# A state-space scan with its warm tokens summed into the initial state, and two products moved to VectorE

## The diff under test

The recurrence over the warm tokens is opened up: the state at the end of them is the sum of each injection times the exponential of A times the steps still to come. So a reversed running sum of the steps (`tails`) takes the place of the steps in the warm part, ScalarE's exponential of it gives the factor of each warm token, and VectorE multiplies and accumulates (`reduce`). The scan then runs over 580 tokens from that initial state. VectorE takes over from GpSimd the injection of the first 216 tokens (`early`, both halves in one instruction) and the upright product. ScalarE's first decays wait for `tail_ok` of their half, not for `du_ok`.

```diff
+EARLY = 216
 STATES = 3
...
-        delta = carve3(HALVES, L)
+        steps = carve3(HALVES, L)
+        delta_w = carve3(HALVES, WARM)
+        start = carve3(2, HALVES)
...
-        hst = [carve3(HALVES, L) for _ in range(STATES)]
+        hst_all = carve(STATES * HALVES * LIVE)
+        hst = [hst_all[:, k * HALVES * LIVE:(k + 1) * HALVES * LIVE].rearrange("p (a n) -> p a n", a=HALVES)
+               for k in range(STATES)]
...
             for G in range(ROWS_B, NS):
-                if G == ROWS_B:
-                    sp.wait_ge(s["dbu_ok"], HALVES)
-                else:
+                sp.wait_ge(s["dbu_ok"], HALVES + G - ROWS_B)
+                if G > ROWS_B:
                     sp.wait_ge(s["dbp_ok"], HALVES * (G - ROWS_B))
                 b_load(G)
...
-                act.activation(decay(m), delta[:, m, :], ACT.Exp, scale=A[:, m, G:G + 1]).then_inc(s["da_ok"], 1)
+                act.activation(decay(m), steps[:, m, :], ACT.Exp, scale=A[:, m, G:G + 1]).then_inc(s["da_ok"], 1)
...
-            act.wait_ge(s["du_ok"], HALVES)
             for m in range(HALVES):
+                act.wait_ge(s["tail_ok"], m + 1)
                 decays(0, m)
...
-                own.done(dve.scalar_tensor_tensor(d, banks(2 - 2 * m), 0.0, t, ALU.max, ALU.add))
+                raw = banks(2 - 2 * m)
+                dve.scalar_tensor_tensor(delta_w[:, m, :], raw[:, 0:WARM], 0.0, t[:, 0:WARM], ALU.max, ALU.add)
+                own.done(dve.scalar_tensor_tensor(steps[:, m, WARM:], raw[:, WARM:], 0.0, t[:, WARM:], ALU.max, ALU.add))
+
+            def tails(m):
+
+                last = WARM - 1
+                dve.memset(steps[:, m, last:WARM], 0.0)
+                dve.tensor_tensor_scan(steps[:, m, last - 1::-1], epsv[:, 1:2].broadcast_to([P, last]),
+                                       delta_w[:, m, last:0:-1], 0.0, ALU.mult, ALU.add).then_inc(s["tail_ok"], 1)
...
+            def early(G):
+
+                dve.wait_ge(b_in[G % ROWS_B], 16 * (G // ROWS_B + 1))
+                if G == 2:
+                    dve.wait_ge(s["y_acc"], 1)
+                row = B_row[G % ROWS_B][:, 0:EARLY].unsqueeze(1).broadcast_to([P, HALVES, EARLY])
+                dve.tensor_tensor(dBu[G % 3][:, :, 0:EARLY], du[:, :, 0:EARLY], row, ALU.mult).then_inc(s["dbu_ok"], 1)
+
+            def reduce(G, m):
+
+                dve.wait_ge(s["dbu_ok"], HALVES + G)
                 if G:
                     dve.wait_ge(s["dbp_ok"], HALVES * (G - 1) + m + 1)
-                else:
-                    dve.wait_ge(s["dbu_ok"], m + 1)
                 dve.wait_ge(s["da_ok"], HALVES * G + m + 1)
+                warm = dBu[G % 3][:, m, 0:WARM]
+                return own.done(dve.scalar_tensor_tensor(warm, decay(m)[:, 0:WARM], 1.0, warm, ALU.mult, ALU.mult,
+                                                         accum_out=start[:, G % 2, m:m + 1]))
+
+            def scan(G, m, summed):
+
+                own.wait(summed)
                 if G >= STATES:
                     dve.wait_ge(s["ht_ps"], T_PAIRS * (G - STATES + 1))
-                    dve.wait_ge(s["hc_ok"], G - STATES + 1)
-                dve.tensor_tensor_scan(hst[G % STATES][:, m, :], decay(m), dBu[G % 3][:, m, :], 0.0, ALU.mult, ALU.add)\
-                    .then_inc(s["h_ok"], 1)
-
+                dve.tensor_tensor_scan(hst[G % STATES][:, m, :], decay(m)[:, WARM:], dBu[G % 3][:, m, WARM:],
+                                       start[:, G % 2, m:m + 1], ALU.mult, ALU.add).then_inc(s["h_ok"], 1)
+
+            def upright_outputs(G):
+
+                dve.wait_ge(s["h_ok"], HALVES * (G + 1))
+                if G >= 2:
+                    dve.wait_ge(s["y_up"], G - 1)
+                row = C_up[:, G, :].unsqueeze(1).broadcast_to([P, HALVES, UPRIGHT])
+                dve.tensor_tensor(up_C[G % 2], hst[G % STATES][:, :, 0:UPRIGHT], row, ALU.mult).then_inc(s["hc_ok"], 1)
+
+            early(1)
             for G in range(NS):
-                for m in range(HALVES):
-                    scan(G, m)
+                summed = reduce(G, 0)
+                if G + 2 < NS:
+                    early(G + 2)
+                scan(G, 0, summed)
+                summed = reduce(G, 1)
+                if G == 1:
+                    dve.wait_ge(s["c_in"], 16)
+                if G:
+                    upright_outputs(G - 1)
+                scan(G, 1, summed)
+            upright_outputs(NS - 1)
...
                     if G >= 3:
                         pool.wait_ge(s["h_ok"], HALVES * (G - 3) + m + 1)
-                    pool.tensor_tensor(dBu[G % 3][:, m, :], du[:, m, :], B_row[G % ROWS_B], ALU.mult)\
+                    pool.tensor_tensor(dBu[G % 3][:, m, EARLY:], du[:, m, EARLY:], B_row[G % ROWS_B][:, EARLY:], ALU.mult)\
                         .then_inc(s["dbp_ok"], 1)
-
-            def upright_outputs(G):
...
-            pool.wait_ge(s["c_in"], 16)
-            for G in range(NS):
-                upright_outputs(G)
-                if G + 3 < NS:
-                    inject(G + 3)
+            for G in range(3, NS):
+                inject(G)
```

More of the change, by code:

```diff
@@ L118, in done, with wait @@
         self.k += 1
-    def wait(self):
-        self.eng.wait_ge(self.sem, self.k)
+        return self.k
+    def wait(self, k=None):
+        self.eng.wait_ge(self.sem, self.k if k is None else k)
 FFN_IN_ATTN = {7: [("wo", 0, 0)], 8: [("dev", 0, 0)], 9: [("var", 0, 0)], 11: [("norm", 0, 0)]}
@@ L229, in adaln_block @@
         u = carve3(HALVES, L)
-        delta = carve3(HALVES, L)
+        steps = carve3(HALVES, L)
+        delta_w = carve3(HALVES, WARM)
+        start = carve3(2, HALVES)
         du = carve3(HALVES, L)
         dBu = [carve3(HALVES, L) for _ in range(2)] + [u]
-        hst = [carve3(HALVES, L) for _ in range(STATES)]
+        hst_all = carve(STATES * HALVES * LIVE)
+        hst = [hst_all[:, k * HALVES * LIVE:(k + 1) * HALVES * LIVE].rearrange("p (a n) -> p a n", a=HALVES)
+               for k in range(STATES)]
         bc = carve(L)
-        wmod_s = hst[0].rearrange("p a n -> p (a n)")[:, 0:6 * D]
-        convw = hst[0].rearrange("p a n -> p (a n)")[:, 6 * D:6 * D + P * TAPS]
+        wmod_s = hst_all[:, 0:6 * D]
+        convw = hst_all[:, 6 * D:6 * D + P * TAPS]
         dtr = lnB[0:RANK + 1, :]
-        spY, spL, spT = dBu[0], dBu[1], hst[1]
+        spY, spL = dBu[0], dBu[1]
+        spT = hst_all[:, 6 * D + P * TAPS:6 * D + P * TAPS + HALVES * L].rearrange("p (a n) -> p a n", a=HALVES)
         LN_TILES = ((P, TILES), (P, TILES), (WIN, CWIN))
@@ L294, in adaln_block @@
             dtr_ps dtr_ok bc_ps bc_ok b_out c_out c_in dt_ps sp_abs sp_y series_ok sp_ok du_ok
-            ct_ps ct_ok dbu_ok dbp_ok da_ok h_ok hc_ok y_acc ht_ps ht_ok yt_acc y_up silu_z gated gated_t back_ps gated_up
+            ct_ps ct_ok dbu_ok dbp_ok tail_ok da_ok h_ok hc_ok y_acc ht_ps ht_ok yt_acc y_up silu_z gated gated_t back_ps gated_up
             mix_ps x1_ok batch_ok
@@ L519, in turn_pair @@
                     for m in range(HALVES):
-                        tokens = slice(T0 + (2 * k + b) * P, T0 + (2 * k + b + 1) * P)
+                        tokens = slice(UPRIGHT + (2 * k + b) * P, UPRIGHT + (2 * k + b + 1) * P)
                         mm = pe.transpose(bank[:, b * DI + m * P:b * DI + (m + 1) * P], hst[G % STATES][:, m, tokens],
@@ L1078, in step_sizes @@
             def step_sizes(m):
-                t, d = spT[:, m, :], delta[:, m, :]
+                t = spT[:, m, :]
                 dve.wait_ge(s["sp_ok"], m + 1)
@@ L1086, in step_sizes @@
                 own.wait()
-                own.done(dve.scalar_tensor_tensor(d, banks(2 - 2 * m), 0.0, t, ALU.max, ALU.add))
+                raw = banks(2 - 2 * m)
[6 more added lines that the diff above has]
+                                       delta_w[:, m, last:0:-1], 0.0, ALU.mult, ALU.add).then_inc(s["tail_ok"], 1)
             def step_inputs(m):
-                d = delta[:, m, :]
-                dve.scalar_tensor_tensor(du[:, m, 0:OFF], d[:, 0:OFF], at["flag"], u[:, m, 0:OFF], ALU.mult, ALU.mult)
-                dve.tensor_tensor(du[:, m, OFF:], d[:, OFF:], u[:, m, OFF:], ALU.mult).then_inc(s["du_ok"], 1)
+                for d, first, last in ((delta_w[:, m, :], 0, WARM), (steps[:, m, WARM:OFF], WARM, OFF)):
+                    dve.scalar_tensor_tensor(du[:, m, first:last], d, at["flag"], u[:, m, first:last], ALU.mult, ALU.mult)
+                dve.tensor_tensor(du[:, m, OFF:], steps[:, m, OFF:], u[:, m, OFF:], ALU.mult).then_inc(s["du_ok"], 1)
             series(0)
             own.wait()
[L1097 to L1102, removed]
+            for m in range(HALVES):
+                step_sizes(m)
+                own.wait()
+                tails(m)
+                step_inputs(m)
             dve.wait_ge(s["du_ok"], HALVES)
@@ L1108, in _ @@
                 dve.tensor_tensor(dBu[0][:, m, :], du[:, m, :], B_row[0], ALU.mult).then_inc(s["dbu_ok"], 1)
-            def scan(G, m):
+            def early(G):
```

(1 more changed line is left out.)

## What the kernel has to compute

```python
u = silu(conv(xn @ W_in) + conv_b)            # 256 channels, 1024 tokens
delta = softplus(dt_r @ W_dt + b_dt)
A = -exp(A_log)                               # 256 channels x 64 states

def step(h, inputs):
    d_t, B_t, C_t, u_t = inputs
    dA = exp(d_t[:, :, None] * A)
    h = h * dA + (d_t * u_t)[:, :, None] * B_t[:, None, :]
    y_t = einsum('bdn,bn->bd', h, C_t)
    return (h, y_t)
```

## The kernel as it stood

| | us |
|---|---|
| median of 3 runs | 583.82 |
| profiled execution, its own time | 580.69 |
| span of its slowest core | 578.9 |
| VectorE busy | 446.7 (77%) |
| GpSimd busy | 402.2 (69%) |
| TensorE busy | 420.2 (73%) |
| ScalarE busy | 341.8 (59%) |

### Its profile

One profiled execution on the slowest core, in us unless ns is written; L12 is line 12 of the kernel. 1 busy time (PEld: TensorE's weight loads), 2 busy tenths in 40 slices (PEclk: granted clock), 3 DMA queues, 4 the chain that ended last, 5 costly groups with the idle time before them and its releaser, 6 DMA issues. The chain is left out here.

```text
span 578.9 us, 6444 instructions; the slowest of 8 cores (572.8 to 578.9 us)
## 1 busy us (share of the span) xinstructions
PE 420.2 (73%) x1998; PEld 271.4 (47%) x1998; DVE 446.7 (77%) x466; ACT 341.8 (59%) x616; POOL 402.2 (69%) x269
## 2 busy tenths in 40 slices
PE   5997356666666666666666666668997999997996
PEld 3734233333333333333333333336864977656973
DVE  1665988888998888888889988883678856587843
ACT  2127257777777777777777777773266752535841
POOL 1333599999999999999999999985343322352310
PEclk9899569999999999999999999999798899997998
DMA  6701643222233322333232223200511000030000
GB/s 171 221 1 52 267 145 106 90 96 110 109 110 110 107 94 92 107 109 110 109 106 102 87 105 110 72 1 1 201 33 41 0 1 2 0 74 0 1 2 21
DMA packets 15960, 47.43 MB, mean 82 GB/s; under 512 B 2147, under 2 KB 4886, under 8 KB 15542
## 3 DMA queue, kind: packets, MB, share of 16 engines
q1 hardware_dynamic: 15670, 46.56, 23.9%
q0 software_dynamic: 256, 0.46, 0.5%
HBM read 44.80 MB, written 0.57 MB: 78 GB/s over the span
## 5 line engine op out<-in xcount | busy, mean ns | idle before, releaser
L1120 DVE TENSOR_TENSOR_SCAN arena<-ps,arena 128x1024 f32<-128x1024 f32 x128 | 286.1, 2277 | 33.1 <-issue 23.6
L1394 POOL TENSOR_TENSOR arena<-arena 128x1024 f32<-128x1024 f32 x126 | 301.7, 2463 | 6.3 <-DVE arena L1093 6.3
L521 PE MATMUL ps<-ident,arena 128*128 128x128 f32 x512 | 83.4, 286 | 117.0 <-DVE arena L1120 117.0
L814 ACT ACTIVATE arena<-ps,arena 128x256 f32<-128x256 f32 x256 | 107.2, 473 | 87.7 <-PE ps L521 87.6
L804 ACT ACTIVATE ps<-arena 128x1024 f32<-128x1024 f32 x128 | 144.1, 1126 | 12.9 <-DVE arena L1093 8.3
L521 PEld LDWEIGHTS ps<-ident,arena 128*128 128x128 f32 x512 | 55.1, 143 | 175.8 <-DVE arena L1120 169.0
L528 PE MATMUL ps<-arena,ident 128*128 128x512 f32 x256 | 132.6, 600 | 0.1
L1445 POOL TENSOR_TENSOR arena<-arena 128x512 f32<-128x512 f32 x18 | 19.3, 1074 | 44.4 <-DVE arena L1247 41.4
L528 PEld LDWEIGHTS ps<-arena,ident 128*128 128x128 f32 x256 | 39.1, 193 | 0.9 <-ACT arena L814 0.9
L534 PEld LDWEIGHTS ps<-arena,ident 128*128 128x128 f32 x128 | 23.8, 191 | 33.5 <-issue 24.6
L1403 POOL TENSOR_TENSOR arena<-arena 128x136 f32<-128x136 f32 x64 | 36.5, 573 | 3.2 <-DVE arena L1120 3.2
(11 more groups left out here) (195 smaller groups left out, 589.0 us busy)
## 6 DMA issues: line engine op xcount, KB each, us to landing
arena<-b_rows SPq DMA_DIRECT2D x64, 512.0 KB, 3.7
arena<-c_rows SPq DMA_DIRECT2D x1, 2176.0 KB, 13.1
arena<-arena SPq DMA_DIRECT2D x4, 512.0 KB, 5.6
first_weights<-in_k_tables SPq DMA_DIRECT2D x1, 1280.0 KB
arena<-in_k_tables SPq DMA_DIRECT2D x1, 1280.0 KB
first_weights<-in_ffn_wqkv SPq DMA_DIRECT2D x1, 768.0 KB
arena<-in_ffn_wqkv SPq DMA_DIRECT2D x1, 768.0 KB
xT<-in_x SPq DMA_DIRECT2D x1, 512.0 KB, 5.7
```

The source lines that it names most:

```text
L521: mm = pe.transpose(bank[:, b * DI + m * P:b * DI + (m + 1) * P], hst[G % STATES][:, m, tokens], ident[:])
L814: o = act.activation(turned_C[n % TURNS][:, b * DI:(b + 1) * DI], bank[:, b * DI:(b + 1) * DI], ACT.Copy, scale=C_cols[:, 2 * k + b, G:G + 1])
L1120: dve.tensor_tensor_scan(hst[G % STATES][:, m, :], decay(m), dBu[G % 3][:, m, :], 0.0, ALU.mult, ALU.add)\
L1394: pool.tensor_tensor(dBu[G % 3][:, m, :], du[:, m, :], B_row[G % ROWS_B], ALU.mult)\
```

## Measured

The edit cost 24.9% of the run time.

| | before | after |
|---|---|---|
| median of 4 runs, us | 583.73 (583.54 to 585.05) | 727.82 (726.65 to 730.28) |
| ratio, 95% interval | | 1.2486 (1.2446 to 1.2526) |
| span of the slowest core, us | 578.9 | 726.0 |
| VectorE busy, us | 446.7 (77%) | 624.7 (86%) |
| GpSimd busy, us | 402.2 (69%) | 322.7 (44%) |

The kernel became slower by 144 us. In four of all the executions (608.68 us of the kernel before, 608.35 and 615.56 with both products back on GpSimd, 686.91 with the early product alone back) the cores of one half of the chip had a lower granted clock than the others, and the ratios and the traces leave them out.

What follows compares the result with a forecast made beforehand. VectorE's chain, held twice a state by GpSimd's products, was taken to bound the recurrence: 64 x (7.4 - 4.99) = 154 us more, plus about 2 for the reversed scans, gave 740 us, range 685 to 770.

Steps and rivals of the forecast that it cites:

- VectorE operations with two SBUF inputs and GpSimd's products exclude each other: In the recurrence, VectorE's early and upright products, with both operands in SBUF, wait for GpSimd's product; earlier 2.52 us against 0.69.
- Operations reading one input from PSUM are not held: In the recurrence, VectorE's scans and new sums read PSUM and run beside GpSimd unheld; scans averaged 2.28 us before.
- GpSimd comes first, twice a state: GpSimd's product starts when a scan releases its buffer; VectorE does a 0.6 us sum, then meets it midway, twice a state.
- The warm sum and the short scan are cheap, and a state takes 7.4 us: Per state: sums about 0.6 us each, scans 1.3; 0.1 + 1.9 + 0.65 + 1.3, then 0.1 + 1.9 + 0.25 + 1.3, say 7.4.
- Every one of the 64 states costs 7.4 us: Across the recurrence, all sixty-four states lengthen alike: 64 x (7.4 - 4.99) = 154 us more.
- About 2 us for the two reversed scans ahead of the loop: Ahead of the recurrence, the two reversed scans add about 2 us.
- Unhindered, a state would take 4.9 us and the kernel 580: Rival: products interleave or miss each other; VectorE's 2.6 + 1.2 + 0.9 and 0.2 gaps give 4.9 us; chance of faster 0.08.

## Looking back

### Why the prediction was right

It said that VectorE's two new products would each be held by a GpSimd product in every state, that the kernel would take 740 us, within 685 to 770, and named 580 us as the outcome if they were not held. Measured: 727.82 us. Main cause, shown: with one operand of each of the two products taken from PSUM, and the same instructions, shapes and waits (the kernel then computes with other numbers), it took 581.68 us. So being held costs 146 us, all of the 144 us lost; without it the kernel would stand at 0.9982 of before (0.9962 to 1.0001), which is hardly to be told from no change.

- *VectorE operations with two SBUF inputs and GpSimd's products exclude each other.* Right. The trace of before showed it outside the loop: 448 columns took 2.52 us behind a GpSimd product and 0.69 alone. In the loop the 432-column product took 2.00 us beside GpSimd's and 0.60 with a PSUM operand, the 136-column one 1.75 and 0.29. It is a wait and not a slowdown: with GpSimd's product cut from 1.90 to 1.42 us and the early one doubled to 888 columns, the early one still took 2.00 us, and the kernel fell to 696.81 us. The Trainium skill's page "SBUF — State Buffer" states this in the section "Who interferes with whom": a VectorE instruction with two SBUF inputs contends with a GpSimd instruction that reads SBUF, for a port pair under an exclusive lock, and the order of issue decides which of the two is blocked. All these runs agree; the other order, with GpSimd held, is in the last section.
- *Operations reading one input from PSUM are not held.* Right. The sums took 0.59 us though GpSimd's product started while they ran. The scans of the changed kernel hardly meet GpSimd: each begins when the held product ends, and GpSimd starts again when the scan ends. Their test is the run with both products back on GpSimd, which then never rests: 1.42 us there against 1.41, and 0.61 for the sums against 0.59. The Trainium skill's page "SBUF — State Buffer" states this too, in the section "Who interferes with whom": a VectorE instruction with at most one SBUF input, outside the two-port modes, does not contend with GpSimd.
- *GpSimd comes first, twice a state.* Right, so that the products did not interleave or miss each other. With less to do, GpSimd waited for a scan to release its buffer and started within 0.2 us of its end, and VectorE's product came 0.37 and 0.30 us after it in the state shown. GpSimd's slack (220 us idle before its products) goes with this order; no run gave GpSimd slack with VectorE's product first.
- *The warm sum and the short scan are cheap, and a state takes 7.4 us.* Right in the main: with both products back on GpSimd the kernel took 585.0 us, 1.0033 of before. A scan of 580 columns took 1.41 us and not the estimated 1.3. That was made up for, as the two held products ended 0.47 and 0.16 us after GpSimd's and not 0.65 and 0.25. The forecast was 7.4 us a state; it was 7.32. The range was met, then, with two sizes off in opposite directions.
- *Every one of the 64 states costs 7.4 us.* Too many. The loop took 460.3 us and not 64 x 7.4 = 474: the first state took 5.5 us, and the last three, in which GpSimd has one product left or none, took 5.9, 4.9 and 5.0. With the 7.32 this is why the kernel stayed 12 us under the forecast of 740.
- *About 2 us for the two reversed scans ahead of the loop.* About right for these, but a term was left out. From the first step of the softplus series to VectorE's first sum it took 22.9 us before and 27.0 after, 4.1 more. Of these, 2.3 us fall on the stretch with the two reversed scans; the first, again with two SBUF inputs, was held behind a GpSimd product and took 2.90 us, the second 1.08. About as much is the early product of state 1, which also runs ahead of the loop and was held for 2.29 us.
- *Unhindered, a state would take 4.9 us and the kernel 580.* Right in size, 4.91 us and 581.68. The reason given, VectorE's work added up, is not what sets it. VectorE's work without the waits is 7.32 - 1.40 - 1.46 = 4.46 us. What lasts 4.9 is a ring that goes once round in a state: TensorE's transposes behind a second scan, ScalarE's copies out of PSUM, ScalarE's next decay, and VectorE's second sum, upright product and second scan. VectorE's part of it was a scan of 2.28 us before; in the run with the PSUM operands it was 255.99 - 253.82 = 2.17 us, hardly less. So even with nothing held the change could have brought little more than the 2 us seen. That this ring is the limit is read from the waits (the second sum waits 0.36 us in each state for ScalarE's decay) and was not tried by an experiment of its own.

The ring was full before the change too. There the scan began 0.09 us after the decay that it reads had ended (252.82 + 1.12 = 253.94), having waited 0.50 us, which the profile puts down to "issue":

```profile
252.82 1.12 ACT L804 ACTIVATE ps<-arena 128x1024 f32<-128x1024 f32 x1
...
254.03 4.47 DVE L1120 TENSOR_TENSOR_SCAN arena<-ps,arena 128x1024 f32<-128x1024 f32 x2 [0.50 <-issue]
```

The loop accounts for the loss: from VectorE's first sum or scan in it to the end of its last scan 319.2 us before and 460.3 after, 141 of the 147 us between the two spans; what follows the loop took 188 us in both.

### What to carry to other kernels

Before moving an elementwise product from GpSimd to VectorE, look where its operands lie. If both are in SBUF while GpSimd still works from SBUF, price it with the whole rest of GpSimd's instruction, and ask which engine is released first. With one operand in PSUM the wait was gone here; what it costs to bring the right operand there was not measured. A 136-column operation with a mean of 1.7 us is a wait counted as busy: compare its time per column with that of its neighbours before believing that the engine is full. And before relieving one engine, find the ring that binds next: here it stood at 4.9 us against 5.0.

### What the runs showed of the hardware

The part of a held operation that is left after GpSimd's end is shorter than the operation alone: 0.47 us against 0.60 for 432 columns, 0.16 against 0.29 for 136. So about 0.13 us of the recorded time of each of these is not lengthened by the hold; why, no run shows.

GpSimd is held as well when VectorE is first. Ahead of the loop of the changed kernel VectorE began a 1024-column product with two SBUF inputs at 71.02 us, which lasted 1.23. GpSimd's 808-column product, issued 0.10 us behind it, took 2.88 us in place of 1.90:

```profile
71.12 2.88 POOL L1440 TENSOR_TENSOR arena<-arena 128x808 f32<-128x808 f32 x1 [8.66 <-DVE arena L1109]
```

A scan is held like a product when neither of its inputs is in PSUM. The two reversed scans in the timeline of the changed kernel, the first issued while GpSimd's line 1432 ran from 60.12 to 62.46 us:

```profile
60.12 2.34 POOL L1432 TENSOR_TENSOR arena<-arena 128x1024 f32<-128x1024 f32 x1
60.49 2.90 DVE L1103 TENSOR_TENSOR_SCAN arena<-epsv,arena 128x443 f32<-128x443 f32 x1
...
68.53 1.08 DVE L1103 TENSOR_TENSOR_SCAN arena<-epsv,arena 128x443 f32<-128x443 f32 x1
```

TensorE's granted clock was lower in the slower recurrence. These rows are of the table by stretches (busy us and count of PE, PEld, DVE, ACT and POOL, then the clock as a share of 2.4 GHz, DMA share, GB/s), 204 to 244 us, first before and then after:

```profile
204.00:244.00 40.00, 25.51 (x113) 14.09 (x112) 35.76 (x16) 29.10 (x50) 40.00 (x25) 1.00 0.30 105
```

```profile
204.00:244.00 40.00, 22.27 (x73) 12.44 (x72) 40.00 (x45) 19.95 (x33) 20.84 (x12) 0.83 0.22 77
```

A mean between 0.5 and 1 is a mix of the two levels, 1.2 and 2.4 GHz. From 90 to 490 us of the changed kernel it was 0.79, with TensorE busy for 61% of the time; before the change it was 1.00 from 90 to 360 us, with TensorE busy for 63%. Nearly the same busy share goes with either clock here, as the same work is busy for longer at the lower one: the 128-column transposes took 349 ns on average after the change and 286 before. What differs is TensorE's idle time before a state's first transposes, 2.9 us on average and at most 4.1 in that stretch, against 1.8 before. The lower clock cost nothing in the state shown: the second decay was ready at 252.59 + 1.12 = 253.71 us, 1.1 us before the sum that reads it began.
